# Linear attention's feature softmax with bias and accumulator of ScalarE's exponential

**Trace summary.** One profiled execution on the slowest core, in us unless ns is written; L12 is line 12 of the kernel. 1 busy time (PEld: TensorE's weight loads), 2 busy tenths in 40 slices (PEclk: granted clock), 3 DMA queues, 4 the chain that ended last, 5 costly groups with the idle time before them and its releaser, 6 DMA issues.

```text
span 278.4 us, 5533 instructions; the slowest of 8 cores (275.0 to 278.4 us)
## 1 busy us (share of the span) xinstructions
PE 232.7 (84%) x2103; PEld 161.9 (58%) x2103; DVE 218.5 (78%) x490; ACT 139.6 (50%) x268; POOL 107.9 (39%) x107
## 2 busy tenths in 40 slices
PE   1879979989896887528859969999987999899993
PEld 0433433333343573215638757878676989789992
DVE  6887767899987699989989797778886676567554
ACT  2437756788874646523545546454532252442320
POOL 5714171000011002588988888787775000100000
PEclk9999968999998999957997999999999999999998
DMA  5999900000000000000000000000000000000000
GB/s 108 246 200 186 308 28 1 4 1 3 3 1 0 4 1 0 0 0 1 2 0 2 0 4 2 0 2 2 0 2 2 2 5 0 0 2 19 0 0 21
DMA packets 9961, 8.10 MB, mean 29 GB/s; under 512 B 3600, under 2 KB 8784, under 8 KB 9936
## 3 DMA queue, kind: packets, MB, share of 16 engines
q1 hardware_dynamic: 9504, 7.74, 11.5%
q10 hardware_dynamic: 432, 0.02, 0.1%
HBM read 7.46 MB, written 0.26 MB: 28 GB/s over the span
## 4 chain that ended last, share of the span: by engine, by line
PE 50%; DVE 26%; issue 7%; POOL 7%; ACT 6%; DMA 2%; SPq 1%; ACTq 0%; DVEq 0%
PE bank L1052 44%; DVE left L956 3%; DVE left L939 3%; DVE fsum L932 2%; DVE fmin L925 2%; POOL left L537 2%; POOL left L528 2%; POOL left L530 2%; DVE right L759 2%; ACT right L625 2%; PE bank L1297 2%; DVE xn L795 1%; DMA left<-in_L_attn_W_o_u 1%; DVE fmax L926 1%; DVE right L747 1%
## 5 line engine op out<-in xcount | busy, mean ns | idle before, releaser
L1052 PE MATMUL bank<-right 128*32 128x256 f32 (+3 forms) x496 | 53.9, 371 | 6.8 <-DMA right<-NMT 2.2
L831 DVE TENSOR_REDUCE NM<-bank 128x1 f32<-128x512 f32 x64 | 40.7, 683 | 9.4 <-PE bank L1052 9.3
L1052 PEld LDWEIGHTS bank<-right 128*32 128x32 f32 (+2 forms) x496 | 20.3, 105 | 36.6 <-issue 11.8
L625 ACT ACTIVATE right<-bank 128x512 f32<-128x512 f32 x64 | 34.6, 595 | 10.3 <-PE bank L1052 10.2
L537 POOL TENSOR_TENSOR left<-left,frec 128x1024 f32<-128x1024 f32 x16 | 30.6, 1910 | 4.8 <-DVE frec L933 4.7
L669 ACT ACTIVATE left<-left 128x1024 f32<-128x1024 f32 x16 | 16.9, 1057 | 29.8 <-POOL left L530 29.8
L1052 PE MATMUL bank<-right,w 128*128 128x256 f32 x128 | 30.6, 382 | 0.3 <-DVE right L1018 0.3
L1052 PE MATMUL bank<-left,right 128*32 128x128 f32 x672 | 21.7, 275 | 5.4 <-DVE left L939 5.3
L710 ACT ACTIVATE right<-bank 128x256 f32<-128x256 f32 x32 | 12.2, 384 | 26.5 <-PE bank L1052 21.7
L1018 DVE TENSOR_TENSOR right<-right,bank 128x256 f32<-128x256 f32 x32 | 13.3, 420 | 15.3 <-ACT right L710 15.1
L1052 PEld LDWEIGHTS bank<-left,right 128*32 128x32 f32 x672 | 17.4, 110 | 13.4 <-DVE left L939 10.4
(11 more groups left out here) (209 smaller groups left out, 433.4 us busy)
## 6 DMA issues: line engine op xcount, KB each, us to landing
w<-in_L_ffn_W SPq DMA_DIRECT2D x2, 1024.0 KB, 11.9
left<-in_L_attn_Wq SPq DMA_DIRECT2D x1, 512.0 KB, 6.1
left<-in_L_attn_Wk SPq DMA_DIRECT2D x1, 512.0 KB, 7.0
wv<-in_L_attn_Wv SPq DMA_DIRECT2D x1, 512.0 KB, 5.2
wo<-in_L_attn_Wo SPq DMA_DIRECT2D x8, 64.0 KB, 4.8
right<-NMT SPq DMA_DIRECT2D x32, 1.0 KB
left<-in_L_wmod SPq DMA_DIRECT2D x1, 384.0 KB, 7.6
xin<-in_L_attn_x SPq DMA_DIRECT2D x1, 256.0 KB, 4.1
```

Of the source, the lines that this page charges most:

```text
L625: nc.scalar.activation(PT[:, 2 * (q % 2):2 * (q % 2) + 2, x, :], bank[3 + p % 3][:, :].rearrange("p (c t) -> p c t", c=2), ACT.Exp, scale= ...
L831: nc.vector.tensor_reduce(NM[:, i, h:h + 1], bank[u % 3][:, :], AX.X, ALU.max, negate=True).then_inc(S["s1_red"], 1)
L1052: return nc.tensor.matmul(o, l, r, start=start, stop=stop)
```

**Timings so far.**

| | before |
|---|---|
| time, median of 3 runs | 280.72 us (279.28 to 300.13) |
| the profiled execution: time, span of its slowest core | 280.46 us, 278.4 us |
| busy in the span: TensorE, VectorE | 232.7 us (84%), 218.5 us (78%) |
| busy in the span: ScalarE, GpSimd | 139.6 us (50%), 107.9 us (39%) |
| `f_exp` (L669): 16 activations of 128 x 1024 | 16.9 us, 1057 ns each |
| `f_shift` on GpSimd (L528, L530): 2 x 16 | 16.7 us and the same again, 1044 ns each |
| `f_sum` on VectorE (L932): 16 sums of 128 x 1024 | 19.3 us, 1208 ns each |

**Computes.**

```python
def _feature_map(t, K):
    f = jnp.einsum('hdf,bhld->bhlf', K, t)
    feats = jnp.concatenate([jax.nn.softmax(f, axis=-1), jax.nn.softmax(-f, axis=-1)], axis=-1)
    return jnp.maximum(feats, EPS)
qf = _feature_map(q, Kq)
kf = _feature_map(k, Kk)
kv = jnp.cumsum(kf[:, :, :, None, :] * v[..., None], axis=2)
o = jnp.einsum('bhlf,bhldf->bhld', qf, kv)
z = jnp.einsum('bhlf,bhlf->bhl', qf, jnp.cumsum(kf, axis=2)) + EPS
o = o / z[..., None]
```

**Modification.** GpSimd's `f_shift` goes. VectorE takes the negated maximum first, then the minimum. ScalarE's `f_exp` reads the raw values in `FR` itself, in 16 activations of 128 x 64 for a unit (8 heads, then 8 heads with the sign turned), each with the extreme as a per-partition bias, each writing its sum into one column of `fsum`. VectorE's sum over the features goes; its reciprocal stays. The raw buffers and the extremes are now released by the exponential.

```diff
@@ GpSimd
-            def f_shift(u):
-                F = feature_rows(u)
-                raw = FR[:, u % 2]
-                pool.wait_ge(S["min_ready"], u + 1)
-                if u >= 8:
-                    pool.wait_ge(S["kv_ps"], 2 * (u // 2) - 6)
-                nc.gpsimd.tensor_tensor(F[:, :, D1:F1], fmin[:, u % 2, :].unsqueeze(2).broadcast_to([P, 8, D1]), raw, ALU.subtract)
-                pool.wait_ge(S["max_ready"], u + 1)
-                nc.gpsimd.tensor_tensor(F[:, :, 0:D1], raw, fmax[:, u % 2, :].unsqueeze(2).broadcast_to([P, 8, D1]),
-                                        ALU.subtract).then_inc(S["m_ready"], 1)
@@ ScalarE
             def f_raw(u):
                 act.wait_ge(S["f_ps"], 3 * (u // 2) + u % 2 + 1)
                 if u >= 2:
-                    act.wait_ge(S["m_ready"], u - 1)
+                    act.wait_ge(S["e_ready"], u - 1)
                 nc.scalar.copy(FR[:, u % 2], feature_bank(u)).then_inc(S["raw_ready"], 1)
 
             def f_exp(u):
-                act.wait_ge(S["m_ready"], u + 1)
-                nc.scalar.activation(feature_rows(u), feature_rows(u), ACT.Exp).then_inc(S["e_ready"], 1)
+                F = feature_rows(u)
+                if u >= 2:
+                    act.wait_ge(S["r_ready"], u - 1)
+                if u >= 8:
+                    act.wait_ge(S["kv_ps"], 2 * (u // 2) - 6)
+                act.wait_ge(S["max_ready"], u + 1)
+                for h in range(8):
+                    nc.scalar.activation(F[:, h, 0:D1], FR[:, u % 2, h], ACT.Exp, bias=fmax[:, u % 2, h:h + 1],
+                                         accum_out=fsum[:, u % 2, 2 * h:2 * h + 1])
+                act.wait_ge(S["min_ready"], u + 1)
+                for h in range(8):
+                    ins = nc.scalar.activation(F[:, h, D1:F1], FR[:, u % 2, h], ACT.Exp, scale=-1.0, bias=fmin[:, u % 2, h:h + 1],
+                                               accum_out=fsum[:, u % 2, 2 * h + 1:2 * h + 2])
+                ins.then_inc(S["e_ready"], 1)
@@ VectorE
             def f_shift(u):
                 f = FR[:, u % 2]
                 dve.wait_ge(S["raw_ready"], u + 1)
                 if u >= 2:
-                    dve.wait_ge(S["m_ready"], u - 1)
+                    dve.wait_ge(S["e_ready"], u - 1)
+                nc.vector.tensor_reduce(fmax[:, u % 2, :], f, AX.X, ALU.max, negate=True).then_inc(S["max_ready"], 1)
                 nc.vector.tensor_reduce(fmin[:, u % 2, :], f, AX.X, ALU.min).then_inc(S["min_ready"], 1)
-                nc.vector.tensor_reduce(fmax[:, u % 2, :], f, AX.X, ALU.max).then_inc(S["max_ready"], 1)
 
             def f_sum(u):
                 dve.wait_ge(S["e_ready"], u + 1)
                 if u >= 2:
                     dve.wait_ge(S["n_ready"], u - 1)
-                step(nc.vector.tensor_reduce(fsum[:, u % 2, :], feature_rows(u).rearrange("p h (s f) -> p (h s) f", s=2), AX.X, ALU.add))
                 nc.vector.reciprocal(frec[:, u % 2, :], fsum[:, u % 2, :]).then_inc(S["r_ready"], 1)
```

More of the change, by code:

```diff
@@ L543, in _ @@
             own = dict(consts=consts, consts2=consts2, rows0=rows0_gates, cols1=cols1_more, gates1=gates1, gate0=gate0, norm_q=power("q"), norm_f=power("f", 2), norm_a=power("a", NT), norm_m=power("m", 2),
-                       gate_wo1=gate_wo1, f_shift=f_shift, f_sum=f_sum)
+                       gate_wo1=gate_wo1, f_sum=f_sum)
             program(lambda name, k: own[name](k) if name in own else None)
```

**After the run.** Run time went up by 12.2%.

| | before | after |
|---|---|---|
| time, median of 4 runs each | 280.05 us (279.28 to 300.13) | 319.81 us (316.57 to 324.19) |
| profiled execution: time, span of its slowest core | 280.46 us, 278.4 us | 316.57 us, 314.5 us |
| ratio after to before | | 1.1224, 95% interval 1.1123 to 1.1325 |

The ratio leaves out executions in which one die ran at a lower clock than the other, as the medians do not; by it the change costs 34 us (0.1224 x 280.05; 31 to 37 by the interval).

What follows compares the result with a forecast made beforehand. The ring of waits in linear attention, with ScalarE bounding the stage, was to grow from 6.11 to 8.9 us: 2.8 us more in about 13 turns, 36 us. Predicted 318 us, 8 times in 10 between 296 and 342.

Steps and rivals of the forecast that it cites:

- What lies on the ring: In linear attention, the change takes 3.02 us from a 6.11 us ring, leaving 3.1 us plus 16 small activations.
- The price of a narrow activation: Each small ScalarE activation: at least 0.2 us plus 0.15 for the accumulator, 0.36 in all, 5.8 us for 16.
- The number of turns: In linear attention, about 13 turns, each 2.8 us longer with a ring of 8.9 us, 36 us in all.
- a little more in the first units: First units of linear attention, where nothing is queued yet: a little more time beyond the 36 us, no size given.
- What bounds the stage after: In linear attention after the change, ScalarE bounds the stage, with a ring of 8.9 us.
- What could be gained at best: In linear attention TensorE is full (5.00 of 5 us), so a shorter ring returns little; VectorE's sum is off the chain.

**Why the prediction was right, and where its steps were off.**

The main cause of the 12%: 16 narrow activations of 128x64, each with a per-partition bias and an accumulator, cost 5.3 us in a ring of waits (instructions of several engines that each wait for the one before, once round for each feature unit) where one activation of 128x1024 had cost 0.97 us and two GpSimd shifts 2.05 us. The ring's turn grew from 6.1 to 8.4 us. The last ten of the 15 turns added 26.7 of the 36.1 us by which the slowest core's span grew, and that core's lower granted clock is in them.

- **What lies on the ring.** The prediction took the shifts and the wide exponential out of the ring and left 3.1 us of other work in it. Right: the other work measured 3.10 us.
- **The price of a narrow activation.** It forecast 0.36 us from start to start, made of about 0.21 for the activation with its bias and a guessed 0.15 for the accumulator. Measured: 0.33, made of 0.24 and 0.09. The activation was taken to last 300 ns and lasted about 342. With the accumulator left out one started every 0.24 us and the kernel took 289.8 us; with the bias left out and the accumulator kept the activation lasted 246 ns and the kernel took 288.6 us. The two errors have opposite signs, and the ring came out at 8.4 us where 8.9 was forecast. The Trainium skill (ScalarE: Activation LUTs, What ACT_TABLE_LOAD costs) puts an activation with a bias pointer at 280 ns plus 0.833 ns for each element, one with immediates at 93 ns less, and the overlap of neighbours at 93 ns. Worked out from it, an estimate, that is 333 and 240 ns at 64 elements, and 240 ns from start to start with a bias; the traces show 341 to 343 and 243 to 246 ns, and 0.24 us, and agree.
- **The number of turns.** This step missed. It counted about 13 turns longer by 2.8 us and "a little more in the first units". Of the 15 turns between the 16 units the first five grew by 0.9 us each, 4.3 us in all. VectorE's own work had held them at 5.7 us before, and after the change ScalarE's own work, busy for 9.9 of 10 us, held them at 6.6. The first exponential also began 2.9 us earlier (109.81 for 112.71), since nothing shifts ahead of it, so that the sixth came only 1.4 us later. Ten turns grew by 2.7 us each on the slowest core. The last unit's exponentials added 4.2 us, and 3.8 us came behind them.
- **The clock.** It wasn't in the sum. TensorE waited four tenths of some stretches, and in the stretches that followed its mean granted clock was 0.64 to 0.67, with TensorE busy throughout, where before it was 1.00. The core with the mean clock of 0.890 took 314.5 us and one with 0.943 took 305.1. Before, these two cores had stood 2.2 us apart, so about 7 us of the slowest core's time go with it, though no run took the clock away by itself. The missing term made up for part of what was counted too much in the ring.
- **What bounds the stage after.** "ScalarE becomes what bounds the stage" was half right. In the first five turns it was so, in either order of its work: with the divisor's copy moved between the two signs, four of them took 26.2 us as before the move, and with the accumulator left out 22.5 us. In the later turns ScalarE was busy for 7.1 of 8.4 us, and the rest was the ring's order. There, with that copy moved, ScalarE worked without a gap for two turns of 7.2 us, and the kernel took 295.4 us.
- **What could be gained at best.** The prediction said that a shorter ring returns little, as TensorE was full, and that VectorE's sum isn't on the chain. On the first: with one wide activation for each sign, no shift at all and VectorE's sum kept, the kernel took 271.9 us, 3.0% under before, with only TensorE on the chain over two of the later turns. On the second: two kernels with rings of 6.93 and 6.96 us, one with the sum and a bias, the other with neither but with the accumulator, took 289.8 and 288.6 us. That holds for the later turns; in the first five of the kernel before, where VectorE was full, the sum was on the chain, and four turns there took 22.5 us with the sum and 21.2 without.

The predicted 318 us stands against 314 us by the ratio (280.05 x 1.1224) and a median of 319.81 us. The closeness owes something to errors of opposite sign: too many turns at the full price and too dear a ring on one side, the clock, the last unit's exponentials and the time behind them left out on the other. That the figure comes this close is luck in part; the ring and what stands in it were right.

**What to carry to other kernels.**

Price a fused form by the starts of its instructions, not by the elements it saves: cutting one activation of 1024 elements into 16 of 64 took more than five times as long, 5.3 us for 0.97. Bias and accumulator, 0.09 us each time, make 2.9 of the 4.3 us more. The rest, about 1.4 us, is an estimate for the cutting alone, as no kernel had narrow activations with neither. Here work moved off two engines onto a third was a loss, as the third stands in a ring of waits in most turns and was soon full in the others. If such work must go into a ring, put what the others wait for (here the divisor's copy) ahead of the part that nobody waits for yet: the same instructions took 295 instead of 314 us.

**What the runs showed of the hardware.**

- An activation with an accumulator is followed by an instruction of its own that reads it out. It lasts 190 to 195 ns and delays the next activation by 0.09 us; from start to start 0.33 us with both, 0.24 with either the bias or the accumulator alone.
- Narrow activations overlap: one lasts 0.34 us and eight in a row start 0.24 us apart.
- Gaps of TensorE cost twice here. The ring's waits left it idle (busy for 0.7 of the 4 us from 154 to 158, and for 0.1 of the 4 us from 174 to 178, on core 2), and the granted clock was then 0.50, the level of 1.2 GHz, for 8 us in which it was busy all the time, before it was back at 1.00. Eight matmuls took 1.71 us at that level and 0.87 at the other. The Trainium skill (TensorE: Matmul & The Clock Gate, Part 1) says that the throttled state is the default and that activity releases it; the order of those rows agrees.
- Cores that run the same program differ in this: in one execution the mean granted clocks were 0.890 to 0.943 and the spans 314.5 to 305.1 us.
